# Ten shared blocks ahead of the expert tiles, with early block sums and gates applied in the tiles

**Profile.** One profiled execution on the slowest core, in us unless ns is written; L12 is line 12 of the kernel. 1 busy time (PEld: TensorE's weight loads), 2 busy tenths in 40 slices (PEclk: granted clock), 3 DMA queues, 4 the chain that ended last, 5 costly groups with the idle time before them and its releaser, 6 DMA issues.

```text
span 811.4 us, 17016 instructions
## 1 busy us (share of the span) xinstructions
PE 698.4 (86%) x4606; PEld 560.6 (69%) x4606; DVE 572.7 (71%) x1786; ACT 488.6 (60%) x1217; POOL 398.7 (49%) x402
## 2 busy tenths in 40 slices
PE   3889989898989999864299799999999999999990
PEld 1657777777777777663167788888877777767770
DVE  4677989898989797763814556655665555527998
ACT  5596959788787776633153466666666666644430
POOL 0000027373737374777670477777777777740000
PEclk9699999999999999987599899999999999999995
DMA  7310123332322323225735233333333333459992
GB/s 190 78 53 27 53 92 101 105 98 80 100 81 85 99 84 100 86 92 181 296 119 188 80 91 103 97 112 103 98 100 106 102 100 99 149 195 306 330 286 64
DMA packets 118239, 99.61 MB, mean 123 GB/s; under 512 B 14814, under 2 KB 103011, under 8 KB 118018
## 3 DMA queue, kind: packets, MB, share of 16 engines
q1 hardware_dynamic: 105410, 73.23, 30.7%
q0 software_dynamic: 12736, 25.30, 8.9%
HBM read 54.51 MB, written 44.87 MB: 122 GB/s over the span
## 4 chain that ended last, share of the span: by engine, by line
PE 44%; DVE 18%; issue 14%; POOL 8%; ACT 8%; DMA 5%; SPq 2%; DVEq 0%; ACTq 0%; POOLq 0%
POOL dy L415 8%; PE PMW L1313 5%; DVE OQ L1043 5%; DVE CA L732 4%; PE WD L1305 4%; PE WD L1215 3%; PE WD L1086 3%; PE PA L1223 3%; PE SM L1096 3%; PE PMW L1183 2%; DMA XQB<-dx2t 2%; PE PA L1305 2%; ACT XN L479 2%; PE PMW L1172 2%; PE SM L1305 2%
## 5 line engine op out<-in xcount | busy, mean ns | idle before, releaser
L408 POOL DMA_INDIRECT dslot<-XW,PU x192 | 196.3, 1022 | 231.0 <-DVE PU L887 174.9
L415 POOL DMA_INDIRECT dy<-YT,XS x206 | 202.3, 982 | 92.6 <-issue 51.8
L1011 DVE COPY WS<-WE 128x642 f32 x206 | 105.5, 512 | 96.1 <-issue 96.1
L1313 PE MATMUL PMW<-WS,HT 128*128 128x128 f32 x824 | 126.3, 276 | 0.0
L648 ACT ACTIVATE XTT<-WD 128x128 f32<-128x128 f32 x206 | 57.0, 277 | 101.6 <-PE WD L1297 101.6
L1313 PEld LDWEIGHTS PMW<-WS,HT 128*128 128x128 f32 x824 | 109.4, 193 | 0.2 <-ACT HT L655 0.2
L1305 PE MATMUL WD<-XTT,WS 128*128 128x128 f32 x416 | 71.1, 295 | 9.7 <-issue 2.6
L1305 PEld LDWEIGHTS WD<-XTT,WS 128*128 128x128 f32 x416 | 55.0, 193 | 28.4 <-issue 24.7
L1017 DVE TENSOR_TENSOR YT<-PMW,WS 128x128 f32<-128x128 f32 x206 | 59.6, 289 | 13.2 <-PE PMW L1313 8.6
L655 ACT ACTIVATE HT<-WD,WS 128x128 f32<-128x128 f32 x208 | 64.4, 366 | 3.6 <-PE WD L1305 3.6
L732 DVE SCALAR_TENSOR_TENSOR CA<-WD,conv_w,CA 128x1023 f32<-128x1023 f32 (+2 forms) x48 | 61.2, 1280 | 7.0 <-ACT CA L441 5.7
(11 more groups left out here) (167 smaller groups left out, 1463.0 us busy)
## 6 DMA issues: line engine op xcount, KB each, us to landing
XS<-dslot SPq DMA_DIRECT2D x206, 64.5 KB, 1.9
YQ<-dy SPq DMA_DIRECT2D x48, 256.0 KB, 4.2
WE<-in_we_dram SPq DMA_DIRECT2D x1, 4815.0 KB, 18.3
XL<-in_x_dram SPq DMA_DIRECT2D x8, 512.0 KB, 4.5
XR<-in_x_dram SPq DMA_DIRECT2D x8, 512.0 KB, 5.8
dx<-X SPq DMA_DIRECT2D x8, 512.0 KB
dxn<-XW SPq DMA_DIRECT2D x8, 512.0 KB, 3.6
dx2t<-X2T SPq DMA_DIRECT2D x8, 512.0 KB, 3.7
```

The costliest lines, as they stand in the source:

```text
L408: g.indirect_dma_start(dslot.ap(), bass.IndirectOffsetOnAxis(ap=PU[m % 2][:, k, t:t + 1], axis=0), XWB[m % 2][:, k, t, :], None).then_inc( ...
L415: g.indirect_dma_start(dy.ap(), bass.IndirectOffsetOnAxis(ap=XS[j.c % UN][:, P:].bitcast(U32), axis=0), YT[j.c % WN][:], None, bounds_chec ...
L1011: v.tensor_copy(WS[j.c % WN][:], WE[:, e]).then_inc(v_ws, 1)
L1313: x = t.matmul(o_slot(j), HT[j.c % 4][:, h], WS[j.c % WN][:, F + FH + P + h * P:F + FH + P + (h + 1) * P], start=(h == 0), stop=(h == FH - 1))
```

**Timings so far.**

| what | value |
|---|---|
| time, median of 3 runs | 810.45 us (810.16 to 815.33) |
| the profiled execution: time, span | 813.15 us, 811.4 us |
| busy share of TensorE, VectorE, ScalarE, GpSimd | 86%, 71%, 60%, 49% |
| wait of the first shared block for its rows (chain of waits) | 383.2 to 401.0 us |
| one shared block on TensorE (chain of waits) | 2.58 + 0.86 + 3.57 us |
| expert tiles, by the chain of waits | 449 to 718 us |
| combine | 718 to 811 us |
| one sum of 128x512 on VectorE | 0.69 us |
| loads of results for the combine (YQ) | 48 of 256 KB |
| expert weights, one load | 4815 KB, 18.3 us to landing |

**Reference program.**

```python
def ffn(x):                       # x: layer norm of x1
    shared_enc = expert_stack(x, sW1, sb1, sW2, sb2).sum(0)     # 128 -> 512 -> 128, gelu
    weights = softmax(x @ gW + gb)                              # 15 experts
    topv, topi = top_k(weights, 3)
    gated = (one_hot(topi, 15) * topv[..., None]).sum(axis=-2)
    router_out = expert_stack(x, rW1, rb1, rW2, rb2)            # 128 -> 256 -> 128, gelu, each
    router_enc = einsum('ebtd,bte->btd', router_out, gated)
    return shared_enc + router_enc + x
x1 = x + mamba(layernorm(x))
out = x1 + ffn(layernorm(x1))
```

**Modification.** The memory of both sets is now paired zone by zone (`zone`), so that some late tensors share a place with tensors that are free sooner. The loop of steps ends two steps earlier, and a written-out epilogue finishes the last two sequences with shared blocks in between. The shared weights are loaded first; the expert weights come in three parts. x1 and its layer norm are summed with the bias of the shared expert for all sixteen blocks before the tiles (`presum`), straight into `YSH`; the shared result is then added from PSUM by VectorE in place of ScalarE's copy (`shared_sum`). The gate travels as a further column of each scattered row. In a tile ScalarE computes gate times bias (`BG`), and `give` computes result times gate plus that. In the tiles VectorE reads the expert's number (`expert`) ahead of `give`, and copies the weights after it. A block's combine is three sums of 128x512.

```diff
-XW_ = P + 1
+XW_ = P + 2
-NQE = 6
-STEPS = range(-3, NB + 2)
+NQE = 10
+STEPS = range(-3, NB - 1)
...
 # SyncE, ahead of the tiles
-            expert_weights()
-            shared_start()
-            for c in range(QD, NQE):
-                shared_in(Tile(0, c, QD))
+            shared_weights()
+            sp.wait_ge(d_st, 16)
+            for c in range(2):
+                shared_in(c)
+            store_x1(NB - 2)
+            store_xn(NB - 2)
+            store(NB - 2)
...
+            first_sums()
...
+            shared_in(2)
+            store_x1(NB - 1)
+            expert_weights(0)
+            shared_in(3)
+            store_xn(NB - 1)
+            store(NB - 1)
+            expert_weights(1)
+            for c in range(4, 8):
+                sums_in(c)
+            expert_weights(2)
...
 # ScalarE, a tile
+                wait(a, v_y, j.at(1, -3))
+                a.activation(BG[:, j.c % 4], WS[:, j.c % WN, F + FH:F + FH + P], ACT.Copy, scale=XS[j.c % UN][:, P + 1:P + 2]).then_inc(a_bg, 1)
...
 # VectorE
+            def presum(c):
+                v.wait_ge(d_aq[c % QD], 32 * (c // QD + 1))
+                v.tensor_tensor(YSH[:, c], AQ[c % QD][:], BQ[c % QD][:], ALU.add).then_inc(v_cs, 1)
+                v.wait_ge(v_cs, c + 1)
+                v.tensor_tensor(YSH[:, c], YSH[:, c], sb2[:].unsqueeze(1).broadcast_to([P, T, P]), ALU.add).then_inc(v_pre, 1)
+            def shared_sum(c):
+                v.wait_ge(p_s2, c + 1)
+                v.wait_ge(v_pre, c + 1)
+                v.tensor_tensor(YSH[:, c], d_slot(Tile(0, c, QD))[:], YSH[:, c], ALU.add).then_inc(v_ysh, 1)
...
-                v.tensor_tensor(YT[j.c % WN][:], o_slot(j), WS[j.c % WN][:, F + FH:F + FH + P], ALU.add).then_inc(v_y, 1)
+                v.scalar_tensor_tensor(YT[j.c % WN][:], o_slot(j), XS[j.c % UN][:, P + 1:P + 2], BG[:, j.c % 4], ALU.mult, ALU.add).then_inc(v_y, 1)
             def tile(j, left):
                 if left > 3:
-                    take(j.next(3))
+                    e = expert(j.next(3))
                 give(j)
+                if left > 3:
+                    take(j.next(3), e)
 # VectorE, combine
-                for r in range(TOPK):
-                    for t in range(T):
-                        so_far = YSH[:, q.index(), t] if r == 0 else YO[:, t]
-                        x = v.scalar_tensor_tensor(YO[:, t], YQ[k][:, r, t], GK[:, b, r, c * T + t:c * T + t + 1], so_far, ALU.mult, ALU.add)
+                v.tensor_tensor(Y[:, 0], Y[:, 0], Y[:, 1], ALU.add).then_inc(v_cq, 1)
+                v.wait_ge(v_ysh, q.c + 1)
+                v.tensor_tensor(Y[:, 2], Y[:, 2], YSH[:, q.c], ALU.add).then_inc(v_cq, 1)
+                v.wait_ge(v_cq, 2 * q.c + 2)
+                v.tensor_tensor(OQ[q.c % 2][:], Y[:, 0], Y[:, 2], ALU.add).then_inc(v_q, 1)
 # TensorE, the last sequence (b) with shared blocks in between
+            ys(b, 1)
+            t.wait_ge(d_sw, 16 * 3)
+            once(t, v_gate[0], m)
+            s_up(0)
+            outp(b)
+            s_up(1)
+            once(t, v_ma[1], b)
+            s_down(0)
+            s_up(2, (0, 1))
+            x2t(b)
+            logits(b)
+            once(t, v_pos, m)
+            s_down(1)
+            s_up(2, (2, 3))
+            ranks(b)
...
+            for c in range(3, NQE):
+                s_up(c)
+                s_down(c - 1)
```

More of the change, by code:

```diff
@@ L1 @@
+import math
 from contextlib import ExitStack
@@ L109, in build, with zone @@
     with ctx:
-        stack = [ctx]
         def sb(name, shape, dt=FP32):
-            return stack[0].enter_context(nc.sbuf_tensor(name, shape, dt))
+            return ctx.enter_context(nc.sbuf_tensor(name, shape, dt))
+        def zone(*sets):
+            size = lambda specs: sum(4 * math.prod(spec[1][1:]) for spec in specs)
+            tensors = []
+            for specs in sets[:-1]:
+                with ExitStack() as place:
+                    tensors += [place.enter_context(nc.sbuf_tensor(name, shape, FP32)) for name, shape in specs]
+            tensors += [sb(*spec) for spec in sets[-1]]
+            rest = max(map(size, sets)) - size(sets[-1])
+            if rest:
+                sb("rest_" + sets[0][0][0], [P, rest // 4])
+            return tensors
         def pb(name, shape, dt=FP32):
@@ L119, in sem @@
             return ctx.enter_context(nc.semaphore(name))
-        ident = sb("ident", [P, P]); GK = sb("GK", [P, NB, TOPK, C])
+        ident = sb("ident", [P, P])
         TROW = sb("TROW", [1, NT], I32); TEXP = sb("TEXP", [1, NT], I32); TTAIL = sb("TTAIL", [1, NE], I32)
         zt = sb("zt", [P, XW_]); sb2 = sb("sb2", [P, P])
-        stack[0] = first
-        XL = [sb(f"XL{k}", [P, C, P]) for k in range(2)]
-        XN = sb("XN", [P, C, P]); XT = sb("XT", [P, L]); CA = sb("CA", [P, EH, L])
@@ L129, in build @@
[L129 to L138, removed]
@@ new lines, in build @@
+        U[0], ZS[0], UT[0], QMK[0], YSH = zone(
+            [("U0", [P, EH, L]), ("ZS0", [P, EH, L]), ("UT0", [P, C, E]), ("QMK0", [P, LV, C, HALF])], [("YSH", [P, NQ, QB // P, P])])
+        U[1], ZS[1], UT[1], QM[0], QM[1], QMK[1], WE, *XS = zone(
+            [("U1", [P, EH, L]), ("ZS1", [P, EH, L]), ("UT1", [P, C, E]), ("QM0", [P, C, P]), ("QM1", [P, C, P]), ("QMK1", [P, LV, C, HALF])],
+            [("WE", [P, NX, NWE])] + [(f"XS{k}", [P, XW_]) for k in range(UN)])
+        W, EX, D0, AB, LN1, DEL, GG, DB, CT, TM, KX[0], KE, *AB_ = zone(
+            [("W", [P, C * C * N]), ("EX", [P, LV + 1, P])] + [(x, [P, C, N]) for x in ("D0", "AB", "LN1", "DEL", "GG", "DB", "CT", "TM")]
+            + [("KX0", [P, LV, P]), ("KE", [P, 2, C, N])], [(f"{x}Q{k}", [P, QB // P, P]) for x in "AB" for k in range(QD)])
@@ new lines, in build @@
+        AQ, BQ = AB_[:QD], AB_[QD:]
+        *XWB, WS, XTT, BG = zone([(f"XW{k}", [P, TOPK, C, XW_]) for k in range(2)],
+                                 [("WS", [P, WN, NWE]), ("XTT", [P, 4, P]), ("BG", [P, 4, P])])
+        XR = [None] * 2; YT = [None] * WN; OQ = [None] * 2
+        XR[0], XR[1], HB, X1, CMP, HT, *out_ = zone(
+            [("XR0", [P, C, P]), ("XR1", [P, C, P]), ("HB", [P, E]), ("X1", [P, C, P])], [("CMP", [1, NT, NX])],
+            [("HT", [P, 4, FH, P])] + [(f"YT{k}", [P, P]) for k in range(WN)] + [(f"OQ{k}", [P, QB // P, P]) for k in range(2)])
@@ new lines, in build @@
+        YT, OQ = out_[:WN], out_[WN:]
+        tlv, msk, DG0, DG1, MT0, MT1, QC, w_in, KX[1], X2T, TF, CN, *YQ = zone(
+            [("tlv", [P, (LV + 1) * P]), ("msk", [P, 4, CG, HALF]), ("DG0", [P, CG, P]), ("DG1", [P, CG, P]), ("MT0", [P, CG, P]), ("MT1", [P, CG, P]),
+             ("QC", [P, LV, HALF]), ("w_in", [P, 2 * E]), ("KX1", [P, LV, P]), ("X2T", [P, L])],
+            [("TF", [1, 4, NT]), ("CN", [1, 6, NE])], [(f"YQ{k}", [P, TOPK, QB // P, P]) for k in range(QD)])
+        DG, MT = [DG0, DG1], [MT0, MT1]
@@ L161, in build @@
         PF = sb("PF", [P, TOPK, C]); PU = [sb(f"PU{k}", [P, TOPK, C], U32) for k in range(2)]
[L162 to L178, removed]
+        CI = idc[0:1].rearrange("p k c -> p (k c)")[:, 0:NE].bitcast(I32)
         WD = [pb(f"WD{k}", [P, 1024]) for k in range(2)]
@@ L280, in store, with shared_weights @@
                 sp.dma_start(dx2t[:, m, :], X2T[:]).then_inc(d_st, 16)
-            def expert_weights():
+            def shared_weights():
                 sp.wait_ge(a_xn, NB)
[L285 to L297, removed]
@@ L317, in _, with expert_weights @@
-            sp.wait_ge(v_zt, 1)
-            for k in range(SPARE):
-                sp.dma_start(dslot[NX * REG + k * P:NX * REG + (k + 1) * P], zt[:]).then_inc(d_z, 16)
+            def expert_weights(k):
+                if k == 0:
+                    for h in range(2):
+                        sp.wait_ge(v_gated[h], NB)
+                        sp.wait_ge(p_y[h], NB)
+                    sp.wait_ge(p_out, NB)
+                sp.dma_start(WE[:, 5 * k:5 * k + 5], d["we"][:, 5 * k:5 * k + 5]).then_inc(d_e, 16)
@@ L320, in _, with first_sums @@
+            def first_sums():
+                sp.wait_ge(p_hb, NB)
+                sp.wait_ge(p_dec, NB)
+                sp.wait_ge(p_lv, NB)
+                sp.wait_ge(v_x, NB)
+                sp.wait_ge(v_m0, NB)
+                sp.wait_ge(p_la[1], NB - 1)
+                sp.wait_ge(p_lq[1], NB - 1)
+                for c in range(QD):
+                    sums_in(c)
             residual(0)
@@ L330, in _ @@
                     store(s - 1)
-            expert_weights()
-            shared_start()
-            for c in range(QD, NQE):
-                shared_in(Tile(0, c, QD))
+            shared_weights()
[5 more added lines that the diff above has]
+            store(NB - 2)
+            sp.wait_ge(d_x1, 16 * (NB - 2))
+            for k in range(2):
+                sp.wait_ge(d_xn[k], 16 * (NB // 2 - 1))
+            sp.wait_ge(d_st, 16 * (NB - 2))
+            first_sums()
+            sp.wait_ge(v_zt, 1)
+            for k in range(SPARE):
```

(231 more changed lines are left out.)

113 lines of the change are left out of this document (50 added, 63 removed).

**After the run.** The edit cost 19.9% of the run time.

The changed kernel takes 973.16 us (median of 4 runs, 972.09 to 1081.69) against 810.31 us before: ratio 1.1988, 95% interval 1.1928 to 1.2048. It is slower by 20%, where I forecast 782 us. In the profiled execution, which took 1081.69 us, TensorE's granted clock fell to half at 650 us and stayed there for the rest of the tiles, while the three other executions agree within 2 us, at a mean clock of 0.955 to 0.959. I read its tiles before 650 us, and speak of the half clock apart.

The account below looks back on a forecast made before the run. It took GpSimd's scatter to bound the tiles and DMA the combine. Start of tiles 2 us earlier, tiles 0, combine 26 us less: 810.5 - 2 - 26 = 782 us, range 770 to 797.

Parts of the forecast that it names:

- The tiles hardly change, 0.: Expert tiles: GpSimd's scatter sets 1.28 us each, ScalarE's and VectorE's added work fits below that, so 0 us change.
- ScalarE's added copy costs nothing.: Expert tiles: ScalarE's extra copy fits below GpSimd's 1.28 us per tile, so it adds 0 us.
- The combine falls by 26 us, to DMA's limit.: Combine: VectorE's and TensorE's work shrinks, DMA at 305 GB/s then binds from about 725 to 785 us, 26 us earlier.
- The tiles start 2 us earlier.: Before the tiles: idle 24 us takes most of four added blocks' 28 us of TensorE; start at 447 us, not 449.
- The strongest way to the other side: Before the tiles: chain to the last ranks can't be overlapped, tiles 28 us later, about 811 us; no chance of its own.

**Why the prediction was wrong.**

The main cause of the measured outcome is the order of two instructions of VectorE in the expert tile. The change put the sum of tile j ahead of the copy of tile j+3's weights. TensorE runs the hidden product of tile j+3 ahead of the second product of tile j+1, and the sum of tile j needs the second product of tile j. So each tile became one serial round: sum, copy, hidden product, second product, next sum, 2.02 us by the timeline in place of 1.28. With the old order put back alone the changed kernel took 825.0 us and not 973.2; with the new order alone in the kernel before it took 945.2 us and not 811.8; and with the new order kept but the copy made for tile j+4 it took 827.9 us. Of the 191 us between the forecast and the measured time the tiles are about 150, and the combine some 36: I forecast a gain of 26 us there and it lost 10. The few that are left are the start of the tiles, forecast 2 us earlier and measured later.

- **"The tiles hardly change, 0."** This is the step that failed. I compared the work of each engine per tile with GpSimd's 1.28 us and saw that it fits below (VectorE's copy and sum take 0.49 + 0.35 us in the changed kernel). That is right and doesn't decide, since I left out what waits for what: with the waits as the new order sets them no engine is full, and the round's length is the tile's time. 206 x (2.02 - 1.28) = 152 us, against the 148 us that the old order gave back.
- **ScalarE's added copy costs nothing.** Right. With the old order and the copy of 0.41 us in place the first and the last sum of the tiles stood 263.4 us apart, against 263.7 before (455.6 to 719.0, 453.9 to 717.6); taking the copy out of the changed kernel, whose bias then lacks its gate, left a tile at 2.02 us while the clock was full.
- **The combine falls by 26 us, to DMA's limit.** Wrong, and the second part of the miss: from the start of the last scatter to the end it took 99.4 us in the changed kernel with the old order of the tile (723.6 to 823.0), against 89.8 before (721.6 to 811.4). VectorE's part did shrink, to three operations of 0.69 us a block. But with two buffers of rows in place of four, and each of the four further loads issued behind the store of a combined block, a round of load, hidden products, result, sum and store took 15.1 to 16.6 us per shared block, and TensorE waited 32.4 us for rows. With that load issued two stores earlier the same stretch took 74 us and the whole kernel 800.0 us. I had used 7.0 us per block of TensorE and 305 GB/s of DMA, the rates of full engines, for a stretch whose waits were new. Over this stretch DMA moved 240 GB/s in the kernel before, 180 in the changed kernel with the old order of the tile, and 241 with the load moved as well, so 305 was a rate that DMA reached in parts of the stretch and not over the whole of it. Even in the last of the three it is 72 us from the landing of the last scatter, at 724.6, to the end, against the 60 us that I gave it.
- **The tiles start 2 us earlier.** Off by 2.5 to 12 us, and wrong in its own terms: 28 us of added blocks in 24 us of idle time, with some of it taken back by a longer chain, is a start at least 4 us later and not 2 earlier. Also, I called DMA full from 370 to 401 us, where its share is 0.47 in the first ten of these. Four more blocks did fit into the middle: TensorE's busy time from 340 to 450 us rose from 70.7 to 95.1 us. The first sum of a tile began at 463.8 us in the profiled execution of the change, at 455.6 and 454.4 in two kernels with the old order and at 458.0 in that with the copy for tile j+4, against 453.9 before. These four are the same up to the copies ahead of the first tile, so the differences among them are as large as the term. The chain of waits of the changed kernel has two loads of rows in it:

```profile
392.51 1.73 PE WD L1319 x4
394.26 10.99 DMA XQB<-dx2t
405.30 5.54 PE WD L1319 x8
...
428.40 4.33 DMA XQB<-dx2t
432.78 5.45 PE WD L1319 x8
```

The first took 11.0 us while DMA was full. But TensorE did other work in most of that time: its own waits for rows from 385 to 460 us are three, 6.6 us in all, where the kernel before had one of 12.1.

```profile
PE WD L1319 <- DMA XQB<-dx2t: 6.6, 3, 2.9
```

From 405.3 us on it works through the blocks that are left with 3.7 us of these waits, to 459.8 us; the tiles start behind them.
- **The strongest way to the other side** was named as a late start of the tiles, with 811 us. They did start late, but by 0.5 to 9.9 us and not by 28; the loss was in the two stages where I only added up busy times.

A second loss rides on the first. At the full clock of 2.4 GHz the loop leaves TensorE 61% busy, with a wait of 0.78 us in each tile. In the profiled execution of the change and in that without ScalarE's copy the granted clock fell to the half, 1.2 GHz, in the tiles and stayed there to their end; a tile then takes 2.93 us, and these executions took 1082 and 1140 us. The 973.2 us hold none of this: the other three executions of the change, 972.1 to 974.0 us, had a mean clock of 0.955 to 0.959. One of two executions of the new order alone had a mean clock of 0.819 and took 1040 us. In the ten executions of the three kernels with the loop of the tiles open the mean clock was 0.939 to 0.970. The Trainium skill (TensorE: Matmul & The Clock Gate, What's actually happening) states that the clock gate has just these two states, and the windows agree: 1.00 on one side of the fall, 0.50 on the other.

**What to carry to other kernels.**

Before an instruction is moved behind a wait, write down who needs its result and when: go round from it through every engine's order back to itself, and add the lengths. If that round spans one tile, it is the tile's time, however little each engine has to do; one tile more between the copy and its use opens it. When a buffer ring is cut from four to two and its loads are issued in one queue with stores that wait for results, draw the same round through the queue. And where all engines are half idle and each waits for another, take the wait's name with care and compare end times.

**What the runs showed of the hardware.**

- TensorE's granted clock can fall in a loop whose waits are short and all alike. In the changed kernel without ScalarE's copy of gate times bias it went from 1.00 to 0.50 at 500 us, where TensorE had been busy 6.20 of the last 10 us with waits of 0.79 us, and it was still at 0.50 at 1000 us, near the end of the tiles, although TensorE was then busy 77% of the time (76.9 us of the 100 from 900 to 1000). What decides when it falls these rows don't tell: in the changed kernel the same round ran until 650 us, and the new order in the kernel before ran once through at a clock of 1.00 from 480 to 840 us.
- At the half clock the four matmuls of a second product took 1.06 us against 0.61, and the weight loads beside them 0.97 against 0.53, while VectorE's and ScalarE's times stayed the same. That turned a round of 2.02 us into one of 2.93, since in a serial round all of TensorE's slowness is part of the time: from the start of a hidden product to that of the second product it took 0.99 us against 0.52.
- A wait for rows cost TensorE more than its length. In the combine of the changed kernel with the old order of the tile the granted clock was 0.50 to 0.83 in windows that hold the waits, and the eight matmuls of 128x512 behind each took 5.41 to 6.54 us, where such a group with no wait ahead of it took 3.62 in the kernel with the load of rows moved.
